# A recommender kernel: dense rest loaded early, four fields by halves, two units ahead until step 32

**Profile.** How to read it: one execution, slowest core, us unless ns; L and a number is a source line. 1 busy time by engine, 2 the same in 40 slices (tenths; PEclk the granted TensorE clock), 3 DMA queues, 4 the chain that set the end, 5 groups by cost and what they waited for, 6 DMA issues and landing times.

```text
span 356.3 us, 6657 instructions
## 1 busy us (share of the span) xinstructions
PE 345.7 (97%) x1982; PEld 281.0 (79%) x1982; DVE 233.2 (65%) x884; ACT 264.2 (74%) x528; POOL 211.2 (59%) x243
## 2 busy tenths in 40 slices
PE   6898999999999999999999999999999999999996
PEld 4676778878888887888888888888888888888675
DVE  5455756556655555665566776767776778877884
ACT  5677977877878888787788777777766777677635
POOL 6777777777777766757557677376766467000000
PEclk9999999999999999999999999999999999999998
DMA  5677888777767766666646667376668587400000
GB/s 150 190 224 235 238 261 285 224 198 199 227 183 223 222 183 191 174 189 191 201 137 196 174 185 240 110 196 190 192 163 197 154 187 162 76 0 3 1 0 2
DMA packets 22450, 60.17 MB, mean 169 GB/s; under 512 B 4962, under 2 KB 5346, under 8 KB 22416
## 3 DMA queue, kind: packets, MB, share of 16 engines
q0 software_dynamic: 13312, 44.42, 46.3%
q1 hardware_dynamic: 8960, 15.33, 14.1%
q10 hardware_dynamic: 144, 0.01, 0.0%
HBM read 58.95 MB, written 0.79 MB: 168 GB/s over the span
## 4 chain that ended last, share of the span: by engine, by line
PE 82%; POOL 9%; issue 4%; DVE 2%; DMA 2%; ACT 1%; DVEq 0%; POOLq 0%; ACTq 0%
PE acc L781 58%; PE xps L762 12%; PE xps L742 10%; POOL gath L380 9%; DMA gath<-table,idx 1%; PE xps L831 1%; DMA kept<-xs 1%; PE acc L856 1%; DVE gathr L627 0%; DVE product L611 0%; ACT xhi L474 0%; PE acc L722 0%; DVE stats L703 0%; DVE wlo L633 0%; ACT xps L463 0%
## 5 line engine op out<-in xcount | busy, mean ns | idle before, releaser
L380 POOL DMA_INDIRECT gath<-table,idx x208 | 203.9, 980 | 68.7 <-issue 58.7
L627 DVE TENSOR_TENSOR xlo<-xps,xhi 128x512 fp32r<-128x512 f32 x167 | 115.4, 692 | 109.7 <-ACT xhi L474 108.2
L781 PE MATMUL acc<-xhi,whi 128*128 128x512 f32 x334 | 163.1, 488 | 0.6 <-DVE xlo L627 0.6
L463 ACT ACTIVATE xps<-xps 128x512 f32<-128x512 f32 x170 | 99.3, 585 | 71.5 <-PE xps L742 70.6
L781 PE MATMUL acc<-xhi,wlo 128*128 128x512 f32 x334 | 131.5, 394 | 0.0
L781 PE MATMUL acc<-xlo,whi 128*128 128x512 f32 x334 | 131.0, 392 | 0.0
L474 ACT CAST xhi<-xps 128x512 fp32r<-128x512 f32 x167 | 99.1, 594 | 5.8 <-PE xps L762 5.8
L762 PEld LDWEIGHTS xps<-identr,gathr 128*128 128x128 f32 x624 | 69.3, 140 | 26.9 <-DMA gath<-table,idx 4.8
L762 PE MATMUL xps<-identr,gathr 128*128 128x128 f32 x624 | 72.0, 239 | 3.7 <-DMA gath<-table,idx 2.8
L781 PEld LDWEIGHTS acc<-xhi,wlo 128*128 128x128 f32 x334 | 62.8, 188 | 14.4
L781 PEld LDWEIGHTS acc<-xlo,whi 128*128 128x128 f32 x334 | 63.5, 190 | 11.3
(11 more groups left out here) (78 smaller groups left out, 117.9 us busy)
## 6 DMA issues: line engine op xcount, KB each, us to landing
wraw<-w1t SPq DMA_DIRECT2D x43, 256.0 KB, 3.5
gath<-table,idx POOLq DMA_INDIRECT x208, 3.9
dense<-parts SPq DMA_DIRECT2D x27, 84.0 KB
parts<-dense SPq DMA_DIRECT2D x3, 255.7 KB, 4.0
dense<-d SPq DMA_DIRECT2D x1, 511.4 KB, 4.9
kept<-small SPq DMA_DIRECT2D x1, 140.0 KB, 2.2
w<-w2t SPq DMA_DIRECT2D x1, 128.0 KB, 5.3
kept<-xs SPq DMA_DIRECT2D x1, 104.0 KB, 2.2
```

Source lines behind the costliest of these rows:

```text
L380: nc.gpsimd.indirect_dma_start(gath[:, f % NA, t, :], None, table, bass.IndirectOffsetOnAxis(ap=idx[:, f, t:t + 1], axis=0)).then_inc(gath ...
L463: nc.scalar.activation(xps[u % NPS][:], xps[u % NPS][:], ACT.Relu).then_inc(relu_done, 1)
L627: nc.vector.tensor_tensor(x_at(xlo, late_lo, u), xps[u % NPS][:], x_at(xhi, late_hi, u).bitcast(f32), ALU.subtract).then_inc(lo_done, 1)
L781: ins = nc.tensor.matmul(acc[t][g][:], weights, moving, start=(kt == 0 and term == 0), stop=(kt == NKT - 1 and term == 2))
```

**Timings so far.**

| what | value |
|---|---|
| median time of 3 runs | 357.32 us (356.68 to 358.01) |
| the profiled execution | 358.09 us, its span 356.3 us |
| TensorE matmul busy | 345.7 us (97%) |
| VectorE busy | 233.2 us (65%) |
| ScalarE busy | 264.2 us (74%) |
| GpSimd busy | 211.2 us (59%) |
| TensorE's waits for gathers | 2.8 us in 4 places |
| TensorE's waits for ScalarE's relu | 0.8 us in 2 places |
| TensorE's waits for the low part | 0.6 us in 1 place |
| granted clock | 0.997 of full speed |

**Reference program.**

```python
offsets = (jnp.arange(F) * V_FIELD)[None, :]          # F = 26 fields, V_FIELD = 1000
X = X_sparse + offsets                                # 1024 x 26 indices
fm1 = jnp.sum(fm1_emb[X], axis=1) + bias
fm1 = fm1 + X_dense @ fm1_dense_W.T + fm1_dense_b
E = emb_tables[:, X, :]                               # 26 tables of 26000 x 16
A = jnp.transpose(E, (1, 0, 2, 3))
P = A * jnp.swapaxes(A, 1, 2)
mask = jnp.triu(jnp.ones((F, F), jnp.float32), 1)
fm2 = jnp.einsum('bijd,ij->b', P, mask)[:, None]
dnn = A.reshape(A.shape[0], DNN_IN)                   # 26 * 26 * 16 = 10816 columns
dnn = dnn + relu(X_dense @ dense_W.T + dense_b)       # 13 dense features
h = relu(_bn(dnn @ W1.T + b1, g1, beta1))             # 256 wide
h = relu(_bn(h @ W2.T + b2, g2, beta2))               # 128 wide
return sigmoid(fm1 + fm2 + h @ Wout.T + bout)
```

**Change tried.** The dense rest is loaded at the start, ahead of weight chunks 1 to 3; these are issued when the halves of the first fields have landed. The order of units takes four fields by halves where it took three. The two first halves of the dense rest's split are done before step 0, the other four in steps 6 to 9, where all six were in steps 7 to 12. The transposes run two units ahead until step 32 where they did until step 8, and three units ahead from there.

```diff
-REST_FROM = 7
+REST_STEPS = (-3, -3, 6, 7, 8, 9)
-EARLY_STEPS = 8
+EARLY_STEPS = 32
-G_FIRST = 3
+G_FIRST = 4
...
             sp.dma_start(xi, xs).then_inc(xs_in, 16)
             sp.dma_start(raw, small).then_inc(small_in, 16)
-            for c in range(2):
+            sp.dma_start(wraw[:, 0, :], w1t[0]).then_inc(w_in[0], 16)
+            sp.dma_start(left[0:DR * DXP, :], d1).then_inc(d1_in, 16)
+            for c in range(1, NWRAW):
+
+                f, g = divmod(c - 1, 2)
+                sp.wait_ge(gathered[f][g], 16 * HALF)
                 sp.dma_start(wraw[:, c, :], w1t[c]).then_inc(w_in[c], 16)
-            for c in range(2, NWRAW):
-
-                sp.wait_ge(gathered[0][c - 2], 16 * HALF)
-                sp.dma_start(wraw[:, c, :], w1t[c]).then_inc(w_in[c], 16)
-            sp.wait_ge(gathered[1][0], 16 * HALF)
-            sp.dma_start(left[0:DR * DXP, :], d1).then_inc(d1_in, 16)
+            sp.wait_ge(gathered[1][1], 16 * HALF)
...
-                if 0 <= s - REST_FROM < 2 * PARTS:
-                    j, h = divmod(s - REST_FROM, 2)
-                    rest_part(j, HALVES[h])
+                for i, at in enumerate(REST_STEPS):
+                    if s == at:
+                        rest_part(i // 2, HALVES[i % 2])
...
             make_wlo(0)
+            for cols in HALVES:
+                rest_rem(0, cols)
...
-                if 1 <= s - REST_FROM <= 2 * (PARTS - 1):
-                    j, h = divmod(s - REST_FROM - 1, 2)
-                    rest_rem(j, HALVES[h])
+                for i, at in enumerate(REST_STEPS):
+                    if s == at + 1 and 2 <= i < 2 * (PARTS - 1):
+                        rest_rem(i // 2, HALVES[i % 2])
```

**Outcome.** The edit saved 0.56% of the run time.

| kernel | median (us) | lowest to highest | runs |
|---|---|---|---|
| before | 357.64 | 356.68 to 358.05 | 6 |
| after | 355.56 | 354.97 to 356.72 | 6 |

The ratio is 0.9944, 95% interval 0.9928 to 0.9960: the change makes the kernel faster by 0.56%, and the medians lie 2.1 us apart. The forecast was 355.2 us, range 353.2 to 358.2.

What follows compares the result with a forecast made beforehand. The prediction took TensorE to bound the kernel, with only idle time near the start to win. From 357.3 us, less 3.4 gained, plus 1.1 for the shorter lead, it got 355.0 and said 355.2 us, range 353.2 to 358.2.

Steps and rivals of the forecast that it cites:

- TensorE is the bound, and only its idle time near the start can be won: Whole kernel: TensorE is busy for 345.7 of 356.3 us, so only its idle time near the start can be won.
- 2.4 us are lost between steps 7 and 16: TensorE, 29.59 to 49.40 us: 19.81 us taken where the regular pace needs 17.4, so 2.4 us are lost.
- The wait for field 3's second half goes: TensorE's wait at 49.40 us: that half is wanted three steps, 5.7 us, later, so the wait goes.
- The wait for field 1's second half goes, and step 7 comes at 28.6 us: TensorE's wait at 29.59 us: the half comes about 1.0 us earlier, so TensorE could be there at 28.6.
- The largest gain is 3.4 us: TensorE's waits and delays from 29.59 to 49.40 us: at most 3.4 us won, with that half 1.0 us earlier.
- The shorter lead costs 1.1 us through ScalarE: Steps 7, 10, 22, 26 and 30: ScalarE's work overruns the step, costing 0.5 + 0.3 + 3 x 0.1 = 1.1 us.
- The way to the slower side: Steps 8 to 32: a dozen kept copies and weight chunks each stall matmuls 0.45 us, giving 359.3 us; slower: 0.13.
- The two rest parts put ahead cost nothing: Near the start: the two parts of the dense rest put ahead fill an idle gap and cost nothing.
- The sum: Whole kernel: 357.3 less 3.4 gained plus 1.1 for the shorter lead gives 355.0 us, stated as 355.2.

**Why the prediction was right in direction and size, and where a step of it missed.**

The kernel went from 357.64 to 355.56 us, ratio 0.9944 (0.9928 to 0.9960). The main cause is a pair of effects that need each other. With the dense rest loaded early, the gathers of field 1's second half are no longer crowded, and TensorE reaches step 7 without a wait: at 28.75 us, where it was 29.59 us, and 29.71 us with the new order and lead but the old loads. And with four fields taken by halves and two units ahead until step 32, TensorE wants field 3's second gathered half three steps of 1.91 us later, so the time won is not lost again in a wait near 49 us. With only the order and lead changed the kernel took 356.69 us, ratio 0.9976 (0.9967 to 0.9985). With only the loads and the split steps changed it took 359.92 us, ratio 1.0063 (1.0046 to 1.0081): slower than before. So the new loads are worth 0.3% with the new order and lead, and cost 0.6% without them.

- **TensorE is the bound, and only its idle time near the start can be won: right.** It is busy for 345.7 us before and 344.8 us after, and in the profiled executions the two are 1.27 us apart in step 33 and 1.37 us at the end: nothing more is won or lost there.
- **2.4 us are lost between steps 7 and 16, in waits for gathers and in ScalarE's delays: right.** ScalarE's share was about half: steps 9 and 12 were 0.7 and 0.5 us over the pace, each with a wait for ScalarE's relu. After the change those two waits are gone.
- **The wait for field 3's second half goes: right.** The 0.76 us wait at 49.40 us has no counterpart, and step 16 comes at 47.95 us.
- **The wait for field 1's second half goes, and step 7 comes at 28.6 us: right.** It came at 28.75 us, with no wait. With the old loads and the new order it came at 29.71 us after a wait of 1.26 us, so the early load is what did it. Step 7 is 0.84 us sooner, where 1.0 us was forecast.
- **"The largest gain is 3.4 us": the step that missed.** It took it that no other gathered half would bind. But weight chunk 4 and w2, issued near 23 us before, now go out near 28 us, and the parts written out, from 34.90 us before, from 28.45 us. In the profiled execution the last gather of field 2's first half took 7.35 us beside them, and step 10 lost 1.8 us. With those transfers held until that half had landed, the gather took 3.56 us and step 10 did not wait for it, which shows that they slow it. That kernel took 355.89 us, ratio 0.9950 (0.9937 to 0.9964), no better than the change. The execution that was profiled was the slowest of its six by 1.0 us, and the 1.8 us are probably not the usual price: with the lead alone put back, the same gather landed within 5.1 us beside the same transfers, and with three fields by halves and all else as in the change, step 10 did not wait for a gather at all. The usual length of this wait in the change itself was not seen.
- **The shorter lead costs 1.1 us through ScalarE: right in kind, more than twice too large.** The count was 0.8 us in steps 7 and 10, and 0.3 us in steps 22, 26 and 30. What ScalarE does in those two steps delays the matmuls three steps later. In the kernel with three fields by halves and the same lead, where nothing else covers it, these steps, 10 and 13, took 2.26 and 2.02 us instead of 1.91: 0.46 us together. With the transfers held they took 2.28 and 2.43 us, but there ScalarE also waits 0.32 us for its weight chunk, which the hold made late. In the change itself the wait for gathers covers the first, and the second is 0.14 us long. From 42 to 77 us the steps run at 1.90 to 1.93 us, so the other 0.3 us did not come. The way to the slower side, 0.45 us in each of a dozen steps, did not occur.
- **The two rest parts put ahead cost nothing: not contradicted.** The transposes of step 1 came at 16.73 to 17.12 us in the six kernels that have them, and at 16.73 us with the new order and lead but the old split; the kernel before had 16.48 us.
- **The sum.** 357.3 - 3.4 + 1.1 gave 355.0, called 355.2; the median is 355.56. The profiled execution gained less, 1.4 us. Between steps 7 and 33 the forecast was 2.4 - 1.1 = 1.3 us; this execution gained 0.43 us there, and the one with the transfers held 1.46 us. The missed wait and the too large price of the lead have opposite signs and offset each other in part. That the median came within 0.4 us of the forecast is thus in part luck, as far as the traces tell: none shows a usual execution of the change.
- **Not in the prediction: the early load's own cost.** Loaded earlier, the dense rest is split and read back earlier too, at 40.10 us and not 47.89 us, beside the gathers of field 3's second half. In the old order, where that half is the last wait that binds, this takes back what step 7 wins. In the profiled execution of that kernel step 16 came at 49.69 us, after a wait of 2.10 us, where it was 49.40 us. With the read held until the half had landed and weight chunk 6 issued ahead of it, order and lead as before, the kernel took 356.42 us, ratio 0.9966 (0.9949 to 0.9983), where without the hold it had 1.0063. The gather issued at 44.01 us landed in 4.16 us instead of 5.64.
- **Order against lead.** They do the same thing twice, and either of them is enough for most of it. With the lead put back alone the ratio was 0.9963 (0.9952 to 0.9974), with the order put back alone 0.9954 (0.9936 to 0.9972), with both put back 1.0063. The last 0.1 to 0.2% of the whole change lies within these intervals.

That gathers and SyncE's loads meet on the same DMA engines is what the Trainium skill says, in "DMA: Bandwidth & Descriptors", section "Issuing engines are not separate DMA queues": transfers started by the scalar, sync or gpsimd engine run on the same 16 DMA engines in the end and interleave. The trace agrees: a gather started by GpSimd landed in 3.56 us with SyncE's transfers held, and with them beside it in 7.35 us in one execution and in up to 5.1 us in another.

Open: why the kernel with the new loads and the old order and lead is usually another 1.7 us over its own profiled execution (359.92 against 358.23 us). No trace shows one of its usual executions.

**What to carry to other kernels.**

When a kernel waits near its start for data that land one after another, list for each piece the time at which it lands and the step that wants it; the last one that binds sets the time, and a transfer moved earlier is only worth something if it doesn't crowd that one. Moving a load moves all that hangs on it: here the written parts came 6.5 to 8.6 us sooner and their read 7.8 us sooner, and they fell on other fields' gathers. So it pays to plan the earlier load together with an order or a lead that wants the critical piece a few steps later: here the load alone made the kernel slower (ratio 1.0063), the order and lead alone a little faster (0.9976), and both together faster still (0.9944). Two cures for one wait, here order and lead, don't add up.

**What the runs showed of the hardware.**

The landing of a small indirect gather varied by a factor of two with what moved beside it. For the last gather of a half it took, from kernel to kernel, 3.56, 3.94, 4.16 and 4.56 us at DMA shares of 0.66 to 0.83, and 4.84, 5.64, 6.22 and 7.35 us at shares of 0.91 and above. But it also varied at about the same share: beside the same transfers, at shares of 0.91 and 0.99, it took 7.35 us in one kernel's profiled execution and at most 5.1 us in another's.

This makes one profile a poor witness for a wait of 1 us: the same kernel spread by 1.75 us over six executions (354.97 to 356.72 us), and the one profiled was at the end of that spread. The granted clock was 0.998 in it, and 0.995 to 1.0 in all the profiled executions, so the clock does not explain these differences.
